# A DLRM tower on one core: a ninth looked-up table, and a first layer in plain fp32

**Trace summary.** One profiled execution on the slowest core, in us unless ns is written; L12 is line 12 of the kernel. 1 busy time (PEld: TensorE's weight loads), 2 busy tenths in 40 slices (PEclk: granted clock), 3 DMA queues, 4 the chain that ended last, 5 costly groups with the idle time before them and its releaser, 6 DMA issues.

```text
span 403.6 us, 10594 instructions
## 1 busy us (share of the span) xinstructions
PE 347.0 (86%) x4244; PEld 328.5 (81%) x4244; DVE 200.3 (50%) x218; ACT 187.6 (46%) x292; POOL 279.7 (69%) x296
## 2 busy tenths in 40 slices
PE   1978888888969898797989799997989798899797
PEld 1977777788959898696979698897979697799696
DVE  5757696655435655461555546462455455240200
ACT  3254454445544545353545435553546455353342
POOL 6778777777777777777777777777777777774000
PEclk9999999899999999998999989998999999899899
DMA  7956253433342424242252524242242424242030
GB/s 210 267 140 189 57 111 71 98 79 86 73 101 63 101 63 89 78 89 71 59 107 63 107 63 89 78 89 72 59 106 63 103 60 92 68 91 58 7 52 1
DMA packets 70856, 35.55 MB, mean 88 GB/s; under 512 B 56549, under 2 KB 64853, under 8 KB 70834
## 3 DMA queue, kind: packets, MB, share of 16 engines
q1 hardware_dynamic: 60142, 16.15, 19.0%
q0 software_dynamic: 9216, 18.89, 18.2%
q10 hardware_dynamic: 1476, 0.19, 0.4%
HBM read 29.22 MB, written 5.98 MB: 87 GB/s over the span
## 4 chain that ended last, share of the span: by engine, by line
POOL 62%; issue 22%; PE 13%; ACT 1%; DMA 1%; POOLq 0%
POOL emb L403 62%; PE ps_t L711 3%; PE ps_g L745 2%; PE ps_m L772 1%; PE ps_m L784 1%; PE ps_t L772 1%; PE ps_m L793 1%; PE ps_t L731 1%; PE ps_g L849 1%; PE ps_t L849 1%; DMA emb<-in_tbl_dram,idx 1%; PE ps_g L784 0%; ACT featT L534 0%; DMA idx<-in_ids_dram 0%; PE ps_g L860 0%
## 5 line engine op out<-in xcount | busy, mean ns | idle before, releaser
L403 POOL DMA_INDIRECT emb<-in_tbl_dram,idx x288 | 278.8, 968 | 89.1 <-issue 87.5
L437 DVE TENSOR_TENSOR onehot<-ps_id,row 125x1024 fp32r<-125x1024 f32 (+3 forms) x136 | 153.6, 1187 | 102.9 <-PE ps_id L694 98.9
L711 PE MATMUL ps_t<-onehot,tab_h 125*128 125x256 f32 (+1 forms) x562 | 155.0, 310 | 6.6 <-DVE tab_l L448 5.5
L711 PE MATMUL ps_t<-onehot,tab_l 125*128 125x256 f32 (+1 forms) x562 | 148.8, 299 | 0.0
L711 PEld LDWEIGHTS ps_t<-onehot,tab_h 125*128 125x128 f32 x562 | 117.8, 210 | 8.0 <-issue 6.1
L711 PEld LDWEIGHTS ps_t<-onehot,tab_l 125*128 125x128 f32 x562 | 117.9, 210 | 0.0
L534 ACT COPY featT<-ps_t 128x512 f32<-128x512 f32 (+1 forms) x96 | 91.5, 1014 | 37.5 <-PE ps_t L731 36.5
L542 ACT COPY featT<-ps_t 128x256 f32<-128x256 f32 x64 | 38.4, 711 | 112.6 <-PE ps_t L711 112.6
L731 PE MATMUL ps_t<-ident,emb 128*128 128x128 f32 x304 | 49.5, 285 | 33.5 <-DMA emb<-in_tbl_dram,idx 27.1
L731 PEld LDWEIGHTS ps_t<-ident,emb 128*128 128x128 f32 x304 | 34.8, 145 | 41.0 <-issue 27.4
L745 PEld LDWEIGHTS ps_g<-featT 128*54 128x54 f32 x2048 | 55.1, 132 | 13.2 <-ACT featT L534 9.3
(11 more groups left out here) (65 smaller groups left out, 171.7 us busy)
## 6 DMA issues: line engine op xcount, KB each, us to landing
gram_dram<-gout SPq DMA_DIRECT2D x62, 91.1 KB
emb<-in_tbl_dram,idx POOLq DMA_INDIRECT x288, 2.5
z_raw<-gram_dram SPq DMA_DIRECT2D x32, 58.5 KB
gout<-in_tbl_dram SPq DMA_DIRECT2D x3, 448.0 KB
emb<-in_r_dense_features_dram SPq DMA_DIRECT2D x16, 64.0 KB, 1.9
featT<-in_tbl_dram SPq DMA_DIRECT2D x2, 448.0 KB
early<-in_tbl_dram SPq DMA_DIRECT2D x2, 448.0 KB
z_raw<-gram_dram SPq DMA_DIRECT2D x16, 52.0 KB
```

What stands on the lines that cost most here:

```text
L403: pool.indirect_dma_start(emb[:, b, k, x, :], None, tables[n - 1][:, :], bass.IndirectOffsetOnAxis(ap=idx[:, b, n - 1:n], axis=0),).then_i ...
L437: nc.vector.tensor_tensor(onehot[:, buffer(x, e), 0:c, 0:w].bitcast(fp32r), numbers, mine, ALU.is_equal).then_inc(s_onehot, 1)
L711: last = nc.tensor.matmul(out, part[:, FIRST[x] + e * c + k, :].bitcast(fp32r), onehot[:, buffer(x, e), k, 0:width(x, i)].bitcast(fp32r), ...
```

**Starting point.**

| what | before |
| --- | --- |
| median of 3 runs | 404.75 us (404.55 to 405.39) |
| the profiled execution's own time | 405.45 us |
| its span | 403.6 us |
| PE busy | 347.0 us (86%) |
| GpSimd (POOL) busy | 279.7 us (69%) |
| VectorE (DVE) busy | 200.3 us (50%) |
| ScalarE (ACT) busy | 187.6 us (46%) |
| granted TensorE clock, mean | 0.969 of full speed |
| gathers, L403 on POOL | x288, 278.8 us busy, 968 ns each, 89.1 us idle before them, 87.5 of it "issue" |
| chain that ended last | POOL 62%, issue 22%, PE 13%, ACT 1%, DMA 1% |

**Reference program.**

```python
e = jnp.stack([tbl_0[ids[:, 0]], ..., tbl_25[ids[:, 25]]], axis=1)      # (2048, 26, 128)
combined = jnp.concatenate([dense_features[:, None, :], sparse_features], axis=1)   # 27 vectors
interactions = jnp.einsum('bnd,bmd->bnm', combined, combined)
z = jnp.concatenate([dense_features, interactions[:, _TRIU_I, _TRIU_J]], axis=1)
h = jnp.concatenate([z, r_dense_features], axis=1)      # 607 columns
h = jnp.maximum(h @ W_top1 + b_top1, 0.0)               # 607 x 512
h = jnp.maximum(h @ W_top2 + b_top2, 0.0)               # 512 x 256
y = h @ W_top3                                          # 256 x 1
```

**Change tried.** Feature 15 (a table of 1250 rows, ten blocks) is looked up instead of gathered, so each tile has 17 gathers. Layer 1 uses one plain fp32 product, on z as the load brings it and on unsplit weights; the splits of z and of the weights on ScalarE and VectorE go. Layer 1 of pair i-1 now stands before the first gram of pair i, and layer 2 of pair i-1 before its second, instead of one pair later. The A tables are loaded first and their one-hots are written ahead; tile 0 looks up the B tables in plain fp32 from the raw tables while those are being split. TensorE runs 18 matmuls with no use at the start (`keep_busy`). `ps_m` has two banks. The second store half of every second tile is issued by ScalarE's queue; before, that held for the last tile only. For the last pair, layer 1 of its first tile comes after the last gram, as layer 1 of its second does.

```diff
-    A, BB = (4, 6, 11, 13), (16, 17, 18, 19)
+    A, BB = (4, 6, 11, 13), (16, 17, 18, 19, 15)
...
-    GROUPS = ((0, 1, 2, 3), (7, 8, 9, 10), (5, 12, 14, 15), (20, 21, 22, 23), (24, 25, 26))
-    NG, GROUP = len(GROUPS), len(GROUPS[0])
+    NB = NL - NA
+    SINGLE = NL - 1
+
+    GROUPS = ((0, 2), (1, 3, 5, 7), (8, 9, 10, 12), (20, 21, 22, 23), (14, 24, 25, 26))
...
-    USES = (("T", 0, 0), ("A", 0), ("T", 0, 1), ("T", 0, 2), ("T", 0, 3), ("A", 1), ("T", 0, 4),
-            ("T", 1, 0), ("B", 0), ("T", 1, 1), ("T", 1, 2), ("T", 1, 3), ("B", 1), ("T", 1, 4))
-    LAST_USES = USES[:11] + (("B", 1), ("T", 1, 3), ("T", 1, 4))
-    PRO = 2
+
+    USES = (("A", 0), ("T", 0, 0), ("T", 0, 1), ("A", 1), ("T", 0, 2), ("T", 0, 3), ("T", 0, 4),
+            ("B", 0), ("B", 1), ("BT",), ("T", 1, 1), ("T", 1, 2), ("T", 1, 3), ("T", 1, 4))
+
+    FIRST_USES = USES[:4] + (("B0", 0), ("T", 0, 2), ("B0", 1), ("T", 0, 3), ("T", 0, 4)) + USES[7:]
     STEADY = len(USES)
...
-        w1_h = sb("w1_h", [P, ZC + 1, H1])
-        w1_l = sb("w1_l", [P, ZC + 1, H1])
+        w1 = sb("w1", [P, ZC + 1, H1])
+        w1_dense2 = sb("w1_dense2", [P, H1])
         w2_sb = sb("w2_sb", [P, HC1, H2])
...
+        def pair_rows(eng, b, c, done):
+
+            cells = scr[b].rearrange("(c s) -> c s", s=P)
+            rows = ZP // SKEW
+            n0, n1 = rows * c, min(rows * (c + 1), F)
+            eng.dma_start(z[0:SKEW * (n1 - n0), c, columns(b)],
+                          cells[n0 * (N + 1):n1 * (N + 1)].rearrange("(n e) s -> n e s", e=N + 1)
+                          [:, 1:SKEW + 1]).then_inc(done, 16)
+            if c == ZC - 1:
+                eng.dma_start(z[ZP - SKEW:ZP, c, columns(b)],
+                              cells[SKEW + 1:SKEW * (N + 1):N + 1]).then_inc(done, 16)
 
...
-            def split_pairs(i, b=None):
-                dve.wait_ge(s_zp_h, i + 1 + (b or 0))
-                cols = columns(b)
-                nc.vector.tensor_tensor(z_l[0:ZP, 0:ZC, cols].bitcast(fp32r), z_raw[:, :, cols], z_h[0:ZP, 0:ZC, cols],
-                                        ALU.subtract).then_inc(s_zp_l, 1)
-
-            def split_dense(i):
-                dve.wait_ge(s_zd_h, i + 1)
-                for b in range(2):
-                    last = nc.vector.tensor_tensor(dense_part(z_l, b).bitcast(fp32r), dense_of(b), dense_part(z_h, b),
-                                                   ALU.subtract)
-                last.then_inc(s_zd_l, 1)
-
             def sum_weights():
                 dve.wait_ge(s_w1, 48)
...
+                plain = static(i) and i < 0
+                if plain:
+                    pe.wait_ge(s_table[x], 32)
+                    products = (raw[x].rearrange("p (c d) -> p c d", d=D),)
+                else:
+                    products = [t[:, FIRST[x]:FIRST[x] + LC[x], :].bitcast(fp32r) for t in (tab_h, tab_l)]
+                if static(i) and i == 0:
...
-            def layer1(i, c, b=None):
-                slot = c % (HC1 // 2)
-                if c == 0:
+            def layer1(i, h):
+
+                if h == 0:
                     if static(i) and i == 0:
-                        pe.wait_ge(s_w1_h, 2)
-                        pe.wait_ge(s_w1_l, 1)
+                        pe.wait_ge(s_w1, 48)
+                        pe.wait_ge(s_wsum, 1)
                         pe.wait_ge(s_w2, 64)
-                    pe.wait_ge(s_zd_h, i + 1)
-                    pe.wait_ge(s_zd_l, i + 1)
-                    pe.wait_ge(s_zp_h, i + 1 + (b or 0))
-                if slot == 0 and b is None:
-                    if c:
-                        pe.wait_ge(s_h1, 2 * i + 1)
-                    elif not static(i) or i:
-                        pe.wait_ge(s_y, i)
-                w_cols = slice(c * P, (c + 1) * P)
-                products = ([(w, z_h, zz) for zz in reversed(range(ZC + 1)) for w in (w1_h, w1_l)]
-                            + [(w1_h, z_l, zz) for zz in reversed(range(ZC + 1))])
-                for k, (w, z, zz) in enumerate(products):
-                    if c == 0 and z is z_l and zz < ZC:
-                        pe.wait_ge(s_zp_l, i + 1 + (b or 0))
-                    rows = P if zz == ZC else ZP
-                    last = nc.tensor.matmul(out1(i, c, b), w[0:rows, zz, w_cols].bitcast(fp32r),
-                                            z[0:rows, zz, columns(b)].bitcast(fp32r),
-                                            start=(k == 0), stop=(k == len(products) - 1))
-                if slot == HC1 // 2 - 1:
-                    last.then_inc(s_p1 if b is None else s_last1, 1)
-
-            def layer2(i, c2, b=None):
-                if c2 == 0 and b is None:
+                    pe.wait_ge(s_zd, i + 1)
+                    for b in range(2):
+                        pe.wait_ge(s_zld[b], 64 * (i + 1))
+                elif from_pair(i, 1):
+                    pe.wait_ge(s_y, i)
+                for c in range(HC1 // 2 * h, HC1 // 2 * (h + 1)):
+                    for zz in reversed(range(ZC + 1)):
+                        rows = P if zz == ZC else ZP
+                        last = nc.tensor.matmul(out1(c), w1[0:rows, zz, c * P:(c + 1) * P], z[0:rows, zz, :],
+                                                start=(zz == ZC), stop=(zz == 0))
+                last.then_inc(s_p1, 1)
...
+            def keep_busy(n):
+
+                for _ in range(n):
+                    nc.tensor.matmul(ps_m[:, 0, 0:P], ident[:], ident[:], start=True, stop=True)
+
+            keep_busy(8)
+            pe.wait_ge(s_ids16, NL)
+            for s in range(2):
+                spread_ids(*START[s])
+            keep_busy(10)
+            pe.wait_ge(s_blank, 1)
 
             def pair(i):
-                transposes(0, 0, i)
-                lookups(("A", 0), i)
-                transposes(0, 1, i)
-                transposes(0, 2, i)
-                if from_pair(i, 2):
-                    layer2(i - 2, 0)
-                transposes(0, 3, i)
-                lookups(("A", 1), i)
-                transposes(0, 4, i)
-                if from_pair(i, 2):
-                    layer2(i - 2, 1)
-                gram(i, 0)
+                first = static(i) and i == 0
                 if from_pair(i, 2):
                     layer3(i - 2)
-                transposes(1, 0, i)
+                lookups(("A", 0), i)
+                transposes(0, 0, i)
+                transposes(0, 1, i)
+                lookups(("A", 1), i)
+                if first:
+                    lookups_tile0(0)
+                transposes(0, 2, i)
+                if first:
+                    lookups_tile0(1)
+                transposes(0, 3, i)
+                if from_pair(i, 1):
+                    layer1(i - 1, 0)
+                transposes(0, 4, i)
+                if from_pair(i, 1):
+                    layer1(i - 1, 1)
+                gram(i, 0)
                 lookups(("B", 0), i)
+                lookups(("B", 1), i)
+                single_and_group0(i)
                 transposes(1, 1, i)
                 if from_pair(i, 1):
-                    layer1(i - 1, 0)
-                transposes(1, 2, i)
+                    layer2(i - 1, 0)
+                for k in range(2, NG):
+                    transposes(1, k, i)
                 if from_pair(i, 1):
-                    layer1(i - 1, 1)
-                if final(i):
-                    lookups(("B", 1), i)
-                    layer1(i - 1, 2)
-                    layer1(i - 1, 3)
-                    transposes(1, 3, i)
-                    transposes(1, 4, i)
-                else:
-                    transposes(1, 3, i)
-                    lookups(("B", 1), i)
-                    if from_pair(i, 1):
-                        layer1(i - 1, 2)
-                    transposes(1, 4, i)
-                    if from_pair(i, 1):
-                        layer1(i - 1, 3)
+                    layer2(i - 1, 1)
                 gram(i, 1)
```

More of the change, by code:

```diff
@@ L206, in turn, with buffer, numbers_bank, step_after_next @@
         def turn(x, i):
-            return NL * (i + 1) + x - NA
+            return x if static(i) and (i < 0 or i == 0 and x < NA) else NL * i + x + NB
         def half(x, i, e):
             return HALF * turn(x, i) + e
-        def buffer(x, e):
-            return BUFFER[HALF * x + e]
+        def buffer(x, i, e):
+            late = HALF * NB if static(i) and (i < 0 or i == 0 and x < NA) else 0
+            return BUFFER[(HALF * x + e - late) % PER_PAIR]
         def half_before(x, i, e):
[L218 to L222, removed]
+            n = half(x, i, e) - RING
+            return None if static(n) and n < 0 else n
+        assert PER_PAIR % RING == 0
+        STEPS = ((0, 1), (2,), (3,), (4, 5), (6, 7), (8,))
+        STEP = [s for s, xs in enumerate(STEPS) for _ in xs]
+        SA = STEP[NA]
+        assert sum(STEPS, ()) == tuple(range(NL)) and len(STEPS) % 2 == 0
+        START = ([(s, 0) for s in range(SA)] + [(s, -1) for s in range(SA, len(STEPS))]
```

(226 more changed lines are left out.)

290 lines of the change are left out of this document (123 added, 167 removed).

**Effect.** New time over old: 1.0072, so slower.

The kernel with the change takes 406.61 us (median of 18 runs, 405.16 to 410.04), the kernel before beside it 404.51 us (median of 18, 402.67 to 405.39): a ratio of 1.0072, 95% interval 1.005 to 1.0094. It is slower by 0.7%, where 389 us was forecast.

A forecast was written before the change was run, and what follows sets the result against it. GpSimd's gathers paced the old kernel, and TensorE would pace the new one. Middle pairs 12 to 13 us less, first pair some 2, end about 1.5: 404.75 - 16 = 389 us, range 381 to 397.

The forecast's parts named there:

- GpSimd sets the pace, and 16 gathers less are 20 us off its time.: GpSimd's gathers: 16 removed at 1.25 us each take off 20 us, the last starting near 349 us instead of 368.6.
- TensorE becomes the pacer.: Middle pairs: GpSimd alone would allow 42.5 us, TensorE's longer pair paces, and about half the 20 us is not collected.
- Its pair is 44.1 us, less 1 to 1.5: a period of 43 to 43.5.: TensorE's middle pair: about 3.2 us longer, 44.1, less 1 to 1.5 us for idleness and lower clock.
- The first pair saves 2 us.: First pair, with the A tables loaded ahead: some 2 us saved.
- Layer 1 may wait 1 to 2 us a pair for z.: Layer 1 stands about 10.5 us behind the gram, z takes about 12 us: a possible wait of 1 to 2 us.
- The way to a slower kernel that the forecast allowed: Every pair waits 2 us for z, then 2 of slow matmuls: period 46.5, 410 us; slower had chance 0.06.
- The end is shorter by 1.5 us, since the copies and subtractions of z go.: After the last gram: the 22.8 us end loses the copies and subtractions of z, about 1.5 us.
- 13 us less in the middle: Middle pairs: seven periods of 1.8 us less each give 12 to 13 us.

**Why the prediction was wrong.**

**The main cause of the outcome.** The ninth lookup moved the pace from GpSimd to TensorE, and TensorE's pair is as long as GpSimd's was: 45.5 us against 45.1, where 43 to 43.5 was forecast, because TensorE also waits 2.7 us a pair for ScalarE. What the end of the kernel gains (4.7 us) is lost in a slow first pair (5.2 us up to its second gram). With feature 15 gathered again and all else of the change kept, the kernel took 397.6 us, 2.1% faster than before; with the ninth table looked up it takes 406.6. With only 4 of that table's 20 matmuls it took 394.6 us, its period down from 45.54 to 44.0 us, so TensorE's work is what the ninth table costs.

**"GpSimd sets the pace, and 16 gathers less are 20 us off its time."** Right for GpSimd alone. With 16 of the ninth table's 20 matmuls left out, it ran through its 34 gathers a pair almost without waiting and started its last at 348.0 us, against 368.6 before and 349 forecast. In the changed kernel it waited 16.3 us for TensorE, and the last gather started at 360.8 us.

**"TensorE becomes the pacer."** Right; the length of its pair was wrong.

**"Its pair is 44.1 us, less 1 to 1.5: a period of 43 to 43.5."** This step failed. The work in it was sized well: layer 1 in plain fp32 takes 2 x 3.46 = 6.9 us a pair as forecast, and TensorE's busy time rose from 40.9 to 42.85 us, at the full clock. By the forecast's own numbers 44.1 less 1 to 1.5 is 42.6 to 43.1, and 42.85 lies in it; the 43 to 43.5 is a slip. The idleness that it subtracts was never in the 40.9 us of busy time. So the prediction left no room for waits: it took a pacing engine to be an engine that never waits. TensorE idles 2.7 us a pair, for ScalarE to empty one of the two banks of `ps_t` (and once, 0.3 us, before the gram):

```profile
213.75 0.39 PE L753 MATMUL ps_t<-ident,emb 128*128 128x128 f32 x2
215.12 0.65 PE L753 MATMUL ps_t<-ident,emb 128*128 128x128 f32 x4 [0.99 <-ACT featT L548]
...
221.29 0.66 PE L753 MATMUL ps_t<-ident,emb 128*128 128x128 f32 x4 [0.58 <-ACT featT L548]
...
248.19 0.66 PE L753 MATMUL ps_t<-ident,emb 128*128 128x128 f32 x4 [0.82 <-ACT featT L540]
```

The new order puts two or four small transposes (0.4 to 0.65 us) behind a lookup of 32 matmuls, and the use after that needs the bank of the lookup, whose copies take 1.2 us. 42.85 + 2.7 = 45.54 us. With a piece of other work, layer 3, put into the longest of these waits the period fell to 44.8 us and the time to 402.7 us. Before, waits for these banks were 0.8 us a pair: layer 1 or layer 2 stood in the other places, or TensorE waited for gathered rows.

**"The first pair saves 2 us."** This step failed as well; the A tables loaded first were to bring it. The first gram did start 4.7 us earlier (39.9 against 44.6), but the second started 5.2 us later, 24.6 us after the first ended. In that stretch of the changed kernel VectorE writes all the one-hots of B and splits two tables, though it had idled 6.6 us just before for the gram:

```profile
43.50:68.10 24.60, 17.25 (x116) 15.77 (x116) 22.24 (x19) 9.86 (x17) 18.81 (x20) 0.86 0.34 77
...
PE ps_t L723 <- DVE onehot L473: 3.8, 2, 2.7
...
51.95 0.55 PE L723 MATMUL ps_t<-onehot,tab_h 125*128 125x256 f32 x1 [2.69 <-DVE onehot L473]
52.30 0.41 PE L723 MATMUL ps_t<-onehot,tab_l 125*128 125x256 f32 x1
52.51 0.41 PE L723 MATMUL ps_t<-onehot,tab_h 125*128 125x256 f32 x1
```

The same stretch of the kernel before, in the columns of the first line:

```profile
48.10:62.90 14.80, 11.56 (x99) 10.53 (x97) 12.62 (x11) 9.82 (x15) 11.14 (x13) 1.00 0.42 93
```

VectorE is busy 22.2 of 24.6 us, and TensorE waits for it. Behind the wait of 2.69 us the matmuls start 0.213 us apart, and the granted clock from 51.9 to 57.8 us is 0.50, the lower level (1.2 GHz); from 57.9 us on they start 0.12 us apart again. The Trainium skill, in "TensorE: Matmul & The Clock Gate", section "Wait — 56ns, not 53.3ns?", gives the distance of starts as N / 1.2 GHz when cold. For 256 columns I estimate 0.213 us from that, and the trace agrees. With part of VectorE's work moved ahead of the first gram's copies the stretch took 17.5 us at the full clock and the kernel 401.0 us.

**"Layer 1 may wait 1 to 2 us a pair for z."** No such wait stands in the middle pairs. Layer 1 starts 12.9 us after the gram's end (254.4 and 267.33 us in one pair) and not 10.5, since layer 3 and the waits for ScalarE stand between them too; the last load of z is issued at 263.7 us, and TensorE waits for no load of z in these pairs. The way to a slower kernel that the forecast allowed, every pair waiting for z and then at half the clock, did not come either: the kernel is slower, but the middle pairs run at the full clock and wait for ScalarE. (44 us with 2 of wait and 2 of slow matmuls would be 48 and not the 46.5 that it names.)

**"The end is shorter by 1.5 us, since the copies and subtractions of z go."** Mis-sized: 22.8 us became 18.1. Before, the end was TensorE's own: after the last gram it ran layer 2 of the pair before the last (3.4 us), layer 1 of both tiles of the last pair (they stand behind the last gram in both kernels) and the rest nearly without a pause. The fp32r matmuls of one tile, 128 columns wide, start as far apart as those of two (this is the kernel before):

```profile
368.88 0.27 PE L711 MATMUL ps_t<-onehot,tab_l 125*128 125x128 f32 x1
368.99 0.28 PE L711 MATMUL ps_t<-onehot,tab_h 125*128 125x128 f32 x1
```

Three of them take 0.33 us for one block, one plain fp32 matmul takes 0.22: two rows each, four rows in 0.45 us, as the last stretch of the kernel after shows behind the load of z:

```profile
388.80 0.87 PE L776 MATMUL ps_g<-featT 128*54 128x54 f32 x28
...
396.37 1.54 SPq L339 DMA_DIRECT2D z<-gram_dram  x2
...
399.10 0.71 PE L879 MATMUL ps_t<-z,w 117*128 117x128 f32 x4 [0.53 <-DMA z<-gram_dram]
399.64 0.61 PE L879 MATMUL ps_g<-z,w 117*128 117x128 f32 x4
400.09 0.61 PE L879 MATMUL ps_t<-z,w 117*128 117x128 f32 x4
```

Layer 1 of the two tiles went from 5.5 and 5.4 us to 3.8 and 4.4, and layer 2 of the pair before the last no longer stands here; 1.3 us of this go into a new wait for ScalarE.

**The account of the two profiled executions.** First gram 4.7 us earlier; from it to the second gram 9.9 us more (28.2 against 18.3, start to start); on to the first gram of the second pair 5.1 us more, since layer 1 now runs there one place earlier (24.4 against 19.4); the next six pairs 2.6 us more (273.2 against 270.6); the last pair from its first gram on 3.9 us less, as it no longer carries that work; the end 4.7 us less. That is 4.3 us more, and the spans differ by 4.2. The forecast had 13 us less in the middle and 2 us less at the start; neither came.

How much of this is the lower clock can be read from the kernel with layer 3 moved: up to the first gram of its second pair it has the same work in the same order, and up to there its trace is at the full clock. Its first gram starts at 37.6 us, its second at 63.8 and the next at 86.9, 5.6 us earlier than in the changed kernel's trace, and TensorE waits 2.7 us for a one-hot there too, without a lower clock behind it. From the end of its first gram to its second are 22.6 us, so of the 24.6 us some 2 are the clock, and 5 are what moving VectorE's work took away. Why the clock falls in one execution and not in another was not found. The moved one-hots and the moved layer 3 were not run together.

**What to carry to other kernels.**

When work goes from the pacing engine to the next one, the new period is that engine's busy time and its waits for buffers together, and those waits are short in the old trace only because slack hides them: walk through the new order and ask for each use of a buffer what has to be emptied first and how long the work between is. A wait of that kind is filled by work that needs no such buffer, as layer 3 showed. And once the pacer is the engine that also starts late, each microsecond lost in the first pair is still there at the end, as the 5.6 us of the moved one-hots were.

**What was not expected of the hardware.**

In these traces an fp32r matmul of 128 columns starts 0.11 us after the one before it, one of 256 columns 0.12 us, so halving the columns saves next to nothing; plain fp32 goes from 0.43 (eight in 3.46 us) to 0.22 us. Three fp32r products beat one plain one by 0.07 us a block at 256 columns (0.36 against 0.43) and lose by 0.11 at 128.
